# A third row class in the block order of a routed expert layer: units 24 to 27 read back behind block 63

### Which function is being tuned?

```python
x = x + xattn(layernorm(x), ctx_1024, mask)      # 16 x 256 queries, 1601 keys, D = 128
x = x + ffn(layernorm(x))

def ffn(x):                                      # 8 experts, top 2, hidden 256
    xn = rms_norm(x, norm_scale)
    scores_topk, idx = jax.lax.top_k(xn @ w_router.T, 2)
    weights = softmax(scores_topk)
    up = moe_linear(xn, idx, w_up)               # row i with the weights of its expert
    u, gate = split(up, 2)
    down = moe_linear(u * silu(gate), idx, w_down)
    return sum(down * weights, over the two choices) + x
```

### Which lines change?

The table of the second part orders its blocks in two classes in place of one: first the rows of units 24 to 27, then those of units 28 to 31. Thus the results of units 0 to 27 are all in `parts` after block 63, and are read back in seven chunks of four units; two chunks of two units remain behind block 70. The number of segments goes from 24 to 32, the number of blocks stays 71. The last ranking on TensorE moves from step 5 to step 7, and what follows from it (places, the scatters, the table, now of 16 steps) moves too. The router work of the last unit leaves `last_post`, where it stood before block 2's gating, and is spread over steps 2 to 6. From block 13 on, the down product of every second block goes to PSUM bank 7 in place of bank 6.

```diff
-    SEGMENTS = 3 * E
+    SECOND_UNITS = UNITS - 4
+    COVERED_2 = TOP_K * SECOND_UNITS + E
+    SEGMENTS = 4 * E
...
-    LAST_RANK = 5
+    LAST_RANK = 7
     TABLE_STEP = LAST_RANK + 3
     AHEAD = 2
+    PAIRED_DOWN = 12
...
-    CHUNKS = [(u, 4) for u in range(0, FIRST_UNITS, 4)] + [(u, 2) for u in range(FIRST_UNITS, UNITS, 2)]
-    FIRST_CHUNKS = FIRST_UNITS // 4
+    CHUNKS = [(u, 4) for u in range(0, SECOND_UNITS, 4)] + [(u, 2) for u in range(SECOND_UNITS, UNITS, 2)]
+    FIRST_CHUNKS = SECOND_UNITS // 4
...
+        def down_bank(m):
+
+            return 7 if m > PAIRED_DOWN and m % 2 else 6
...
             def load_parts(n):
 
                 u, units = CHUNKS[n]
-                done = COVERED if u < FIRST_UNITS else NB
-                if u in (0, FIRST_UNITS):
+                done = COVERED if u < FIRST_UNITS else COVERED_2 if u < SECOND_UNITS else NB
+                if u in (0, FIRST_UNITS, SECOND_UNITS):
                     for m in range(done - XR, done):
                         sent(sp, m)
...
             coefficients(B // 2, 0)
-            count_batch(B - 1)
             scatter(4 * (B - 2) + 2)
             scatter(4 * (B - 2) + 3)
             for m in range(NB):
+                if m == 1:
+                    count_batch(B - 1)
                 if m == 5:
                     name_results(B - 1)
-                n = m - LAST_RANK - 2
+                n = m - LAST_RANK + 1
                 if n >= 0 and n % 3 == 0 and n // 3 < 2 * TOP_K:
                     scatter(4 * (B - 1) + n // 3)
                 send_result(m)
...
                 if m == 4:
                     norm_unit(UNITS - 1)
+                if m == 5:
                     second_gate(UNITS - 1)
-                if m == 5:
                     add_skip(UNITS - 1)
...
+                touched = ends_f[:, 2 if n < 2 else 1].unsqueeze(2).broadcast_to([P, E, UNITS])
                 if n == 0:
-                    dve.tensor_copy(row_end[:], ends_f[:, 1]).then_inc(s_ends, 1)
-                    then(dve.tensor_tensor(filled[:], ends_f[:, 1].unsqueeze(2).broadcast_to([P, E, UNITS]), limit[:], ALU.is_gt))
-                if n == 1:
-                    then(dve.tensor_reduce(reached[:, 2], filled[:], AX.X, ALU.add))
-                if n == 2:
-                    then(dve.tensor_tensor(segments[:, 2 * E:SEGMENTS], reached[:, 2], reached[:, 1], ALU.subtract))
+                    dve.tensor_copy(row_end[:], ends_f[:, 2]).then_inc(s_ends, 1)
+                if n in (0, 2):
+                    then(dve.tensor_tensor(filled[:], touched, limit[:], ALU.is_gt))
+                if n in (1, 3):
+                    then(dve.tensor_reduce(reached[:, 3 - n // 2], filled[:], AX.X, ALU.add))
+                if n == 4:
+                    dve.tensor_copy(starts[:, 3 * E:SEGMENTS], reached[:, 2])
+                    then(dve.tensor_tensor(segments[:, 2 * E:SEGMENTS].rearrange("p (a e) -> p a e", e=E), reached[:, 2:4],
+                                           reached[:, 1:3], ALU.subtract))
                     then(dve.tensor_tensor_scan(begins[:, 1:SEGMENTS + 1], ones[:, 0:SEGMENTS], segments[:], 0.0, ALU.mult, ALU.add))
...
                 post_sum(i, 3)
                 gates_sum(i, 2)
                 post(i, 3)
-                gates_first(i, 2)
                 ln2_stats(i, 3)
-                best(i, 3)
-                ln2_moments(i, 3)
-                best_index(i, 3)
-                ln2_var(i, 3)
-                best_difference(i, 3)
-                best_number(i, 3)
-                gates_second(i, 2)
-                gates_hot(i, 3)
...
             def late(m):
 
+                i = PAIRS - 1
+                if m == 2:
+                    ln2_moments(i, 3)
+                    gates_first(i, 2)
+                    ln2_var(i, 3)
+                if m == 3:
+                    best(i, 3)
+                    gates_second(i, 2)
+                    best_index(i, 3)
                 if m == 4:
-                    gates_sum(PAIRS - 1, 3)
-                    gates_first(PAIRS - 1, 3)
-                    gates_second(PAIRS - 1, 3)
+                    best_difference(i, 3)
+                    best_number(i, 3)
+                    gates_hot(i, 3)
+                if m == 6:
+                    gates_sum(i, 3)
+                    gates_first(i, 3)
+                    gates_second(i, 3)
...
-                    wait(pe, s_y2, m - 3)
+                    wait(pe, s_y2, m - 3 if m <= PAIRED_DOWN else m - 4)
+                    if m == PAIRED_DOWN + 1:
+                        pe.wait_ge(s_spot, B)
                     for c in range(HC):
-                        last = pe.matmul(ps_o[:, 0:D], hid_t[:, (m - 3) % 2, c * P:(c + 1) * P],
+                        last = pe.matmul(ps[:, down_bank(m), 0:D], hid_t[:, (m - 3) % 2, c * P:(c + 1) * P],
```

More of the change, by code:

```diff
@@ L220, in xattn_moe @@
         filled = sb("filled", [P, E, UNITS])
-        reached = sb("reached", [P, 3, E])
+        reached = sb("reached", [P, 4, E])
         segments = sb("segments", [P, SEGMENTS])
@@ L230, in xattn_moe @@
         start_f = sb("start_f", [P, FULL])
-        ends_f = sb("ends_f", [P, PHASES, E])
+        ends_f = sb("ends_f", [P, 3, E])
         row_end = sb("row_end", [P, E], I32)
@@ L618, in _ @@
             pool.iota(limit_i[:], pattern=[[REGION, E], [P, UNITS]], base=0, channel_multiplier=0).then_inc(s_tables, 1)
-            pool.iota(regions_i[:, 0:SEGMENTS], pattern=[[0, 3], [REGION, E]], base=0,
+            pool.iota(regions_i[:, 0:SEGMENTS], pattern=[[0, 4], [REGION, E]], base=0,
                       channel_multiplier=0).then_inc(s_tables, 1)
@@ L879, in step @@
                     sent(act, n - YR)
-                    act.activation(blk_y[:, n % YR], ps_o[:, 0:D], ACT.Copy,
+                    act.activation(blk_y[:, n % YR], ps[:, down_bank(m), 0:D], ACT.Copy,
                                    scale=blk_x[:, n % XR, D + 1:D + 2]).then_inc(s_y2, 1)
@@ L1175, in even_slot @@
                     ln1_moments(i + 1, k // 2)
-                if u == FIRST_UNITS + 2:
+                if u == FIRST_UNITS + 4:
                     table_full()
@@ L1221, in odd_slot @@
                     find_places((u - 3) // 2)
-                if u == FIRST_UNITS + 3:
+                if u == FIRST_UNITS + 5:
                     table_rows()
@@ L1275, in find_places @@
                 dve.wait_ge(s_rank, b + 1)
-                if 2 * b + 2 in (FIRST_UNITS, UNITS):
-                    g = 0 if 2 * b + 2 == FIRST_UNITS else 1
+                if 2 * b + 2 in (FIRST_UNITS, SECOND_UNITS, UNITS):
+                    g = (FIRST_UNITS, SECOND_UNITS, UNITS).index(2 * b + 2)
                     then(dve.tensor_copy(ends_f[:, g], ps_misc[:, RANK + 2 * E:RANK + 3 * E]))
@@ L1306, in table_full @@
                 then(reach(1, ends_f[:, 0], FIRST_UNITS, 0, ALU.is_gt))
-                dve.tensor_copy(starts[:, E:SEGMENTS].rearrange("p (a e) -> p a e", e=E), reached[:, 0:2])
+                dve.tensor_copy(starts[:, E:3 * E].rearrange("p (a e) -> p a e", e=E), reached[:, 0:2])
                 dve.tensor_tensor(segments[:, E:2 * E], reached[:, 1], reached[:, 0], ALU.subtract)
@@ L1335, in table_rest @@
                     then(dve.tensor_tensor_scan(begins[:, 1:SEGMENTS + 1], ones[:, 0:SEGMENTS], segments[:], 0.0, ALU.mult, ALU.add))
-                if n == 3:
+                if n == 5:
                     then(dve.tensor_tensor(offsets[:], starts[:], begins[:], ALU.subtract))
                     then(dve.scalar_tensor_tensor(offsets[:], offsets[:], float(P), regions[:], ALU.mult, ALU.add))
-                if n == 4:
+                if n == 6:
                     then(dve.tensor_tensor(jump[:], offsets[:, 1:SEGMENTS + 1], offsets[:, 0:SEGMENTS], ALU.subtract))
-                if n == 5:
+                if n == 7:
@@ L1342, in table_rest @@
                     then(dve.tensor_tensor(passed, begins[:, 1:SEGMENTS + 1].unsqueeze(1).broadcast_to([P, js, SEGMENTS]),
                                            count_f[:, FULL:NB].unsqueeze(2).broadcast_to([P, js, SEGMENTS]), ALU.is_le))
-                if n == 7:
+                if n == 9:
                     then(dve.tensor_reduce(owner_f[:, 0:js], passed, AX.X, ALU.add))
-                if n == 8:
-                    then(dve.tensor_tensor(turns[:, 0:js], passed[:, :, E - 1], passed[:, :, 2 * E - 1], ALU.add))
+                if n == 10:
+                    then(dve.tensor_reduce(turns[:, 0:js], passed[:, :, E - 1:3 * E:E], AX.X, ALU.add))
@@ L1348, in table_rest @@
                     then(dve.scalar_tensor_tensor(owner_f[:, 0:js], turns[:, 0:js], -float(E), owner_f[:, 0:js], ALU.mult,
                                                   ALU.add))
-                if n == 9:
+                if n == 11:
                     dve.tensor_scalar(owner[:, FULL:NB], owner_f[:, 0:js], E - 1.0, None, ALU.min)
-                if n == 10:
+                if n == 12:
```

(4 more changed lines are left out.)

### What does the profiler show before the change?

The page is one execution under the profiler, slowest core; times in us unless marked ns, Lnnn a source line. Parts: engine busy times, 40 slices in busy tenths (PEclk is TensorE's granted clock), DMA queues, the critical chain, the costliest instruction groups (busy, mean ns, idle before and its releaser), DMA issues.

```text
span 387.6 us, 9983 instructions
## 1 busy us (share of the span) xinstructions
PE 358.9 (93%) x2608; PEld 336.9 (87%) x2608; DVE 321.6 (83%) x1387; ACT 268.3 (69%) x616; POOL 221.6 (57%) x393
## 2 busy tenths in 40 slices
PE   6689999999999999999999998998999999999930
PEld 6679999999999999999999987897888888888820
DVE  3857898998998999989989999777899777777693
ACT  3146778777777777777776864775887888787720
POOL 6102236665665764755656635738777776666650
PEclk9769999999999999999999999999999999999975
DMA  6892754945837738629539447420234644335746
GB/s 214 211 314 92 256 149 177 290 122 223 276 99 262 245 106 285 210 107 318 180 127 324 140 161 188 98 57 28 78 98 104 138 112 105 91 84 166 283 148 218
DMA packets 58132, 66.69 MB, mean 172 GB/s; under 512 B 6080, under 2 KB 49488, under 8 KB 58080
## 3 DMA queue, kind: packets, MB, share of 16 engines
q1 hardware_dynamic: 51520, 55.21, 46.2%
q0 software_dynamic: 4320, 8.92, 6.7%
q10 hardware_dynamic: 2240, 1.94, 1.5%
HBM read 53.95 MB, written 12.11 MB: 170 GB/s over the span
## 4 chain that ended last, share of the span: by engine, by line
PE 80%; DVE 5%; issue 5%; DMA 4%; SPq 3%; ACT 1%; POOL 1%; POOLq 0%; DVEq 0%; ACTq 0%
PE ps L1548 21%; PE ps L1511 16%; PE ps L1688 13%; PE ps L1528 11%; PE ps L1725 8%; PE ps L1714 4%; PE ps L1558 2%; PE ps L1664 2%; PE ps L1488 2%; DMA ctxt_in<-ctx_cols 2%; PE ps L1495 1%; DMA attention<-parts 1%; SPq L430 1%; POOL parts L670 1%; ACT attention L731 1%
## 5 line engine op out<-in xcount | busy, mean ns | idle before, releaser
L1548 PE MATMUL ps<-attention,ctx_sb 128*128 128x128 f32 (+1 forms) x832 | 104.7, 277 | 2.9 <-issue 1.7
L1548 PEld LDWEIGHTS ps<-attention,ctx_sb 128*128 128x128 f32 (+1 forms) x832 | 98.5, 191 | 4.0 <-issue 2.1
L670 POOL DMA_INDIRECT parts<-ctxt_in,blk_x x71 | 69.2, 974 | 28.3 <-ACT ctxt_in L880 17.0
L594 POOL DMA_INDIRECT rows_in<-kept,place x64 | 70.9, 1108 | 17.2 <-issue 16.8
L739 ACT ACTIVATE attention<-ps 128x512 f32<-128x512 f32 x96 | 55.9, 599 | 35.3 <-PE ps L1528 35.3
L731 ACT ACTIVATE attention<-attention,ebias 128x1601 f32<-128x1601 f32 x32 | 52.3, 1636 | 18.7 <-DVE ebias L1010 17.3
L992 DVE CUSTOM_DVE_ANT_0 attention<-ps,mbias 128x1608 f32<-128x1608 f32 x32 | 58.5, 1828 | 5.6 <-issue 5.5
L1528 PE MATMUL ps<-ident,attention 128*128 128x128 f32 (+1 forms) x416 | 61.9, 275 | 1.3 <-ACT attention L731 1.3
L561 POOL TENSOR_TENSOR rstd<-ve,minus_half 128x2 f32<-128x2 f32 x32 | 23.0, 719 | 65.8 <-DVE ve L1053 65.8
L1528 PEld LDWEIGHTS ps<-ident,attention 128*128 128x128 f32 (+1 forms) x416 | 50.6, 142 | 4.9 <-ACT attention L731 1.7
L1511 PE MATMUL ps<-ctxt_high,gt_high 128*128 128x402 f32 x128 | 50.8, 397 | 4.2 <-DVE ctxt_low L1110 2.7
(11 more groups left out here) (172 smaller groups left out, 768.6 us busy)
## 6 DMA issues: line engine op xcount, KB each, us to landing
ctxt_in<-ctx_cols SPq DMA_DIRECT2D x16, 800.5 KB, 6.5
ctx_sb<-ctx_rows SPq DMA_DIRECT2D x16, 768.0 KB
mbias<-mbias_dram SPq DMA_DIRECT2D x15, 800.5 KB, 6.2
blk_x<-rows_in SPq DMA_DIRECT2D x71, 65.0 KB, 2.0
attention<-parts SPq DMA_DIRECT2D x6, 512.0 KB, 7.2
x_in<-x SPq DMA_DIRECT2D x16, 128.0 KB, 2.2
wup_in<-w_up_t SPq DMA_DIRECT2D x8, 256.0 KB
out<-base_all ACTq DMA_DIRECT2D x6, 256.0 KB, 2.9
```

What stands on the lines that cost most here:

```text
L594: pool.indirect_dma_start(rows_in, bass.IndirectOffsetOnAxis(ap=place[:, c, u:u + 1], axis=0), kept[:, u % KEPT, c], None).then_inc(s_scat ...
L670: pool.indirect_dma_start(parts, bass.IndirectOffsetOnAxis(ap=blk_x[:, m % XR, D:D + 1].bitcast(I32), axis=0), blk_y[:, m % YR], None).the ...
L1548: last = pe.matmul(ps_o[:, 0:P], ctx_sb[0:n, j, t], probs_t[0:n, t * P:(t + 1) * P], start=t == 0, stop=t == KT - 1)
```

### How long did it take before?

| what | value |
|---|---|
| median of 3 runs | 389.62 us (389.18 to 390.95) |
| the profiled execution | 390.37 us, its span 387.6 us |
| TensorE matmul busy | 358.9 us, 93% of the span |
| VectorE busy | 321.6 us, 83% |
| ScalarE busy | 268.3 us, 69% |
| GpSimd busy | 221.6 us, 57% |
| granted TensorE clock, mean | 0.969 |

### Did it help?

New time over old: 0.9867, so faster.

The changed kernel took 384.24 us (median of 4, 383.86 to 385.96) against 389.44 us (389.18 to 390.95) of the kernel before: a ratio of 0.9867, 95% interval 0.9828 to 0.9907, or 5.2 us. 387.2 us were forecast, 386.0 to 389.0 us.

A forecast was written before the change was run, and what follows sets the result against it. From the first expert blocks on, TensorE was taken to bound the kernel. 389.62 - 2.1 (end) - 0.5 (start of the expert stage) + 0.2 (longer table) = 387.2 us, range 386.0 to 389.0 us.

The forecast's parts named there:

- the first one: Expert stage: TensorE bounds it, so the table, router work and second bank are beside TensorE except at the stage's two ends.
- The end: After the last block: units 24 to 27 load behind block 63, two pairs of additions remain, 2.1 us sooner.
- The "if": End of the kernel: if the first chunk lands as before, at 381.62 us, two pairs of additions end at 383.3 us.
- The longer table: Expert stage, VectorE: three passes grow from 720 to 960 elements, 0.3 us free in a block; 0.2 us added for stalls.
- The start of the expert stage: Last unit's router chain on VectorE spread over three later steps, against a 0.9 us TensorE wait: 0.5 us less.
- The second bank: Down product's second PSUM bank: gives nothing, as the last scatters end at 375.27 us whether or not TensorE is sooner.
- The fixed end: Last scatters on GpSimd, 1.3 us apart, end at 375.27 us whether or not TensorE is sooner.
- The slower side: Expert stage: longer passes and router steps stop TensorE at several blocks, 4 us in all, giving 391.6 us; slower 0.05.

### Why was the prediction too high?

What was forecast: 2.1 us less at the end, 0.5 us less at the start of the expert stage, 0.2 us more for the longer table, nothing from the second bank, 389.62 - 2.4 = 387.2 us. Measured were 384.24 us, 5.2 us less than before.

- **The step that failed is the first one: that the change acts only at the two ends of the expert stage.** It leaves out that the change also moves the making of the first table, the order of the first 41 blocks on VectorE, from the attention slots of units 26 and 27 to those of units 28 and 29. This is the main cause of the outcome. In the kernel before, the two parts of the table hold VectorE from 224.6 to 227.3 us and from 234.7 to 237.2 us. The maxima of units 28 and 29, a sum and a copy that TensorE's products wait for stand behind them, and TensorE is idle for 3.48 us of the stretch from 220 to 250 us; in the changed kernel it is idle for 0.15 us. The kernel before with only the table moved two slots later took 386.88 us for 390.01 us (0.9919, 0.9893 to 0.9945), and the changed kernel with only the table moved back went from a ratio of 0.9867 (0.9828 to 0.9907) to 0.9943 (0.9927 to 0.9960). So 3.0 to 3.1 us of the 5.2 us come from a term that the sum does not have. With it, the sum would have been 384.1 us, close to the 384.24 us measured by luck, because the errors below cancel.
- **What the move costs at its new place.** At the maximum of unit 29 the changed kernel is 4.45 us ahead; by that of unit 31 only 3.13 us are left, as the table now stands ahead of the maxima of units 30 and 31. The last split of keys takes 1.83 us of VectorE. In the changed kernel it is done at 232.52 us, ahead of both parts of the table; in the kernel before it stood right behind the second part, at 237.10 us. That the later place costs less because so little is left to prepare there fits this, but no run tests it apart.
- **The end: the mechanism was right, the size of its value was not.** Forecast were two pairs of additions less, 2.1 us, if the first chunk behind the last block lands as before. The two pairs and their waits did save 2.2 us, and from block 70's gating (its tanh on ScalarE) to the end the two profiled executions differ by 1.96 us. But with only the reading back put back, the changed kernel took 385.55 us, a ratio of 0.9894 for 0.9867: 1.05 us, with overlapping intervals. The "if" did not hold. Between these two kernels, which differ in the reading alone, the first late pair of additions starts 7.58 us after the last scatter's start with the sooner reading and 6.02 us without it. Over all profiled kernels it is 7.80 us in the mean of five that read sooner and 6.70 us in three that don't. The profiled execution of the kernel before, with 7.37 us the slowest of those three, hid this.
- **The longer table: right in kind, under-sized.** 0.2 us were forecast for stalls and 0.92 us were measured between blocks 15 and 30 (0.87 us with the row class alone in the kernel before). A pass over the table takes 1.15 us for 0.90 us and there are four of them, not three, so they grow by 1.0 us in all; the forecast set 0.3 us of free time of VectorE in a block against that, and TensorE lost nearly the whole of it. The Trainium skill, "VectorE: DVE Perf Modes", section on the TRN2 errata, gives (N + 151) / 0.96 ns for a float32 tensor_tensor addition of N elements. Taken over to the comparison and the product of these passes, that makes 907 ns for 720 elements and 1157 ns for 960, an estimate from the page, and the trace agrees with 0.90 and 1.15 us.
- **The start of the expert stage: right, a little under-sized.** Spreading the last unit's router work on VectorE was to give 0.5 us; blocks 3 to 9 take 0.78 us less, and with that work back in one piece the 0.9 us wait of TensorE is back and the stretch takes 10.25 us for 9.42 us. The timed runs can't tell 0.8 us (ratios 0.9872 and 0.9867).
- **The second bank: wrong.** That it gives nothing was argued from the last scatters: that they follow each other at 1.3 us on GpSimd and end at 375.27 us whether or not TensorE is sooner. The pace held; from block 70's gating to the last scatter's start it takes 5.68 or 5.69 us in all eight profiled kernels, with one bank or two. The fixed end did not: this chain moves with TensorE, and the last scatter starts at 370.90 us in the changed kernel, for 374.25 us before. And the bank acts ahead of the last scatters. With one bank TensorE falls behind by up to 0.23 us at every eighth block and by 0.3 us at block 68; with only the bank put back, blocks 30 to 68 took 57.19 us for 56.31 us and the kernel 385.56 us, a ratio of 0.9897 for 0.9867 (1.2 us, with overlapping intervals). Between the two profiled executions it is only 0.27 us: the profiled execution of the kernel before has 56.58 us there, the other kernels with one bank 56.93 to 57.19 us.

So the parts, as isolated: 3.0 for the first table, 0.8 for the router work, 1.2 for the bank and 1.05 for the sooner reading, less 0.9 for the longer passes, make 5.15 us, against 5.2 us measured. The sum mixes timed differences, each uncertain by about 1 us, with traced ones, so its closeness is partly luck.

The row class alone, with the old bank and the old router work, gave no gain (1.0002, 0.9987 to 1.0017), and 1.05 - 0.9 = 0.15 us would follow from the parts. So what the change is built around, the third class with its sooner reading and its longer table, is worth next to nothing by itself here. The slower side that the forecast named, stalls of 4 us in all from the longer passes and the router steps (389.62 - 2.1 + 4 is 391.5 us, not 391.6), did not come: the longer passes cost 0.9 us. What stays open is what comes late at every eighth block, and why the profiled ends of kernels with the same end differ by 0.8 us.

### What carries over to other kernels?

Go through the whole diff for work that changes its slot before the sum is made: two lines that move small work on VectorE out of the slots where it delays the producer of the main engine's input were worth more here than the new mechanism around them. A list of waits of one stage is blind to the others; the busy time of the bounding engine by stretches over the whole span, held against its share elsewhere, shows in one look where 3.5 us are idle. And a transfer brought forward to free the end can meet the transfers that the end depends on: here it took 2.2 us of work away from the end and gave about 1 us.

### What did the runs show of the hardware?

- A scatter's landing time differed with what else was under way: the last one of the same size took 3.85 to 4.90 us in the five profiled kernels with a read of `parts` shortly ahead of it, and at most 2.65, at most 2.73 and 3.42 us in the three without. That the read is the cause was not shown apart from the other traffic and from the bank.
- Stalls of 0.05 to 0.23 us of TensorE that come back every eight blocks stand in no list of waits, and show only in the distances between repeats of one instruction.
- The time from the start of the span to a fixed event (unit 27's maximum) differed by 1.5 us between profiled executions (220.28 to 221.82 us), though the work up to there is the same but for a few constants, more than most effects of this study. It goes with TensorE's mean granted clock in the first 40 us: 220.28 to 220.91 us at 0.91 of full speed, 221.04 us at 0.87, 221.25 to 221.82 us at 0.83; from 40 to 220 us all eight have the full clock. Up to block 30 the distances between events inside the trace agree to 0.2 us where the code is the same; from block 70 to the end they don't (16.88 to 17.98 us in the kernels that read sooner).
